# A decoder layer's shared expert computed by four blocks at a time, with routing, the first convolution head and the load of x reordered

### What does this kernel compute?

```python
x = layernorm(x + attn(x))          # 16 heads; keys and values masked to 32 positions of 128
x = layernorm(x + xattn(ctx, ctx, x))  # per head: causal convolution of k*v by FFT, times q, summed
x = layernorm(x + ffn(x))
def ffn(x):                          # E = 16 experts, I = 176, the shared expert has SI = 352
    scores = sigmoid(x @ gate_w.T)
    topv, topi = top_k(scores, 2)
    topv = topv / topv.sum(-1, keepdims=True)
    y = mlp(x, sw1, sw2, sw3)        # shared: (silu(x @ sw1.T) * (x @ sw3.T)) @ sw2.T
    for each expert e: y += mlp(x, w1[e], w2[e], w3[e]) * weight_of(e)
    return y
```

### What was edited?

The shared expert takes four blocks at once: weights are stationary, 512 columns move, in twelve units (four groups of blocks, three pieces of the 352 hidden features, `SP_`). Products thus come out transposed. They are gated by VectorE, split into three bfloat16 parts by ScalarE and VectorE, and the down projection runs on these parts in bfloat16; the transposes fall away. Ranks and counts use sums of one-hot rows per set of blocks. The exponentials of the first twelve blocks' gate scores move from GpSimd's power to ScalarE; the weights follow from them without the former reciprocal of each score. In the first convolution head, products with the context come one step earlier on GpSimd, both convolutions stand ahead of the last transpose of x1, and ScalarE copies an earlier block first. x lies position-major in DRAM, so that each partition reads one run of 4 KB per load, and ScalarE issues two loads later. `stay_busy` adds matmuls whose results nobody reads in three of TensorE's waits. Renamed semaphores and buffer declarations are left out below.

```diff
...
-                sp.dma_start(xall[:, q * 4:q * 4 + 4, :], x_v[:, q * 4:q * 4 + 4, :]).then_inc(xall_in[q], 16)
+                sp.dma_start(xall[:, q * 4:q * 4 + 4, :], x[:, q * 4:q * 4 + 4, :]).then_inc(xall_in[q], 16)
...
+            def load_parts(b):
+                g = b // BG
                 sp.wait_ge(parts_ready, b + 1)
-                if not (known(b) and b < RING):
-                    sp.wait_ge(sa_done, b - RING + 1)
-                sp.dma_start_transpose(xp[k][:, :, :], parts[:, one(b), 0:PARTS].rearrange("p o d -> p (o d)")
-                                       ).then_inc(xp_in[k], 16)
+                if g >= 2:
+                    sp.wait_ge(sa_done, 3 * (g - 1))
+                sp.dma_start_transpose(xq[g % 2][:, b % BG, :, :], parts[:, one(b), 0:PARTS].rearrange("p o d -> p (o d)")
+                                       ).then_inc(shp_in[g % 2], 16)
...
+            for b in range(BG, 2 * BG):
+                load_parts(b)
+            for k in range(W2_PARTS):
+                r = slice(k * E // W2_PARTS, (k + 1) * E // W2_PARTS)
+                sp.dma_start(w2s[:, r, :, :], w2[:, r, :, :]).then_inc(w2_in, 16)
+            for b in range(2 * BG, B):
+                load_parts(b)
...
+            def stay_busy(out, square, n):
+
+                for k in range(n):
+                    pe.matmul(out, square, square, start=True, stop=True)
+            pe.wait_ge(pick_zero, 1)
+            stay_busy(p_o[:, 0:P], pick[:, 0, 0, :], 22)
             queries(0)
...
+            stay_busy(p_y[:, P:2 * P], ident, 4)
             pe.wait_ge(pick_done, 1)
...
             convolve(0, 0, 0)
+            turn_x1(B - 2, 0)
             pe.wait_ge(shifted_ready, B)
             pe.wait_ge(p_ready, B)
             pe.wait_ge(res_ready, B)
+            convolve(0, 1, 0)
             turn_x1(B - 1, 1)
-            convolve(0, 1, 0)
+            pe.wait_ge(attn_ready, B)
+            stay_busy(p_o[:, 2 * P:3 * P], ident, 9)
...
+            def shared_up(u, lo=0, hi=12):
+
+                g, k = u // 3, u % 3
+                first, n = SP_[k]
+                if lo == 0:
+                    pe.wait_ge(shp_in[g % 2], 16 * BG * (g // 2 + 1))
+                    if u == 0:
+                        pe.wait_ge(prod_done, 2 * HEADS)
+                    elif u == 1:
+                        pe.wait_ge(logit_ready, HEADS)
+                        pe.wait_ge(x2T_ready, HEADS)
+                    else:
+                        pe.wait_ge(sh_ready, u - 1)
+                steps_up = [(q, c, m) for q in range(3) for c in range(C) for m in range(2)]
+                for q, c, m in steps_up[lo:hi]:
+                    last = pe.matmul(p_pair[u % 2][m][0:n, :], sw13s[:, c, m * SI + first:m * SI + first + n],
+                                     xq[g % 2][:, :, q * C + c, :], start=(q == 0 and c == 0), stop=(q == 2 and c == C - 1))
+                if hi == 12:
                     last.then_inc(sa_done, 1)
...
+                last = pe.matmul(p_rank[:, lo * TOP:hi * TOP, :], cstb[:, B_STRI:B_STRI + P], hot[:, lo * TOP:hi * TOP, :],
+                                 start=(g == 0), stop=False)
+                if hi < HEADS:
+                    pe.matmul(p_rank[:, hi * TOP:NB, :], cstb[:, B_ONES:B_ONES + P],
+                              hsum[:, g:g + 1, :].to_broadcast([P, NB - hi * TOP, E]), start=False, stop=False)
+                for n in range(lo * TOP, hi * TOP - 1):
+                    last = pe.matmul(p_rank[:, n + 1:hi * TOP, :], cstb[:, B_ONES:B_ONES + P],
+                                     hot[:, n:n + 1, :].to_broadcast([P, hi * TOP - 1 - n, E]),
+                                     start=False, stop=(n == NB - 2))
+                return last
...
+                if g < len(HOT_SETS) - 1:
+                    return pe.matmul(p_count, cstb[:, B_ONES:B_ONES + P], hsum[:, g, :], start=(g == 0), stop=False)
+                for n in range(HOT_SETS[g][0] * TOP, NB):
+                    last = pe.matmul(p_count, cstb[:, B_ONES:B_ONES + P], hot[:, n, :], start=False, stop=(n == NB - 1))
...
-            rank_of(0)
+            pe.wait_ge(ffn_in, 16 * 2)
+            shared_up(0, 0, 1)
...
+            rank_of(0)
+            shared_up(0, 1, 2)
...
+            rank_of(1)
+            shared_up(0, 2, 5)
+            turn_x2(HEADS - 1, 1)
+            score(HEADS - 2, 0)
             rank_of(2)
+            for g in range(3):
+                count_of(g)
             score(HEADS - 1, 1)
+            shared_up(0, 5, 8)
             rank_of(3)
...
+            count_of(4).then_inc(rank_done, 1)
+            shared_up(0, 10, 12)
+
+            def shared_down(g):
+                last_g = g == B // BG - 1
+
+                def block(i, ks):
+                    for k in ks:
+                        lo, n = SP_[k]
+                        u = 3 * g + k
+                        pe.wait_ge(sparts_ready, u + 1 if u < SU - 1 else SU + i // 2)
+                        for q in range(3):
+                            last = pe.matmul(p_z[i // 2][:, i % 2 * D:(i % 2 + 1) * D],
+                                             shp[u % SLOTS_H][0:n, q, i * S:(i + 1) * S], sw2s[0:n, k, :],
+                                             start=(k == 0 and q == 0), stop=(k == 2 and q == 2))
+                    return last
+                if g >= 1:
+                    pe.wait_ge(z0_ready, 2 * g - 1)
+                if not last_g:
+                    block(0, range(3))
+                    block(1, range(3)).then_inc(z_done, 1)
+                    if g >= 1:
+                        pe.wait_ge(z0_ready, 2 * g)
+                    block(2, range(3))
+                else:
+                    block(0, (0, 1))
+                    pe.wait_ge(z0_ready, 2 * g)
+                    block(2, (0, 1))
+                    block(0, (2,))
+                    block(1, range(3)).then_inc(z_done, 1)
+                    block(2, (2,))
+                block(3, range(3)).then_inc(z_done, 1)
...
-            steps(pe, shared, first=4, last=4, ways=RING)
+            for u in range(1, SU):
+                shared_up(u)
+                if u >= 4 and u % 3 == 1:
+                    shared_down(u // 3 - 1)
+            shared_down(B // BG - 1)
+            pe.wait_ge(sh_ready, SU + 1)
...
+                        v.tensor_reduce(hsum[:, g, :], hot[:, n, :].rearrange("p n e -> p e n"), AX.X, ALU.add
+                                        ).then_inc(hot_ready, 1)
...
+            def mult(u, r, i=0):
+                n = SP_[u % 3][1]
+                v.wait_ge(ssil_ready, u + 1 + i)
+                if u > 0:
+                    v.wait_ge(srest_ready, u)
+                v.tensor_tensor(p_mult[i][0:n, r], ssil[0:n, r], p_pair[u % 2][1][0:n, r], ALU.mult).then_inc(sh_ready, 1)
+
+            def share_rest(u, r, i=0):
+                n = SP_[u % 3][1]
+                v.wait_ge(shigh_ready, u + 1 + i)
+                if u > 0:
+                    v.wait_ge(sparts_ready, u)
+                v.tensor_tensor(p_left[i][0:n, r], p_mult[i][0:n, r], shp[u % SLOTS_H][0:n, 0, r], ALU.subtract
+                                ).then_inc(srest_ready, 1)
+
+            def share_low(u, r, i=0):
+                n = SP_[u % 3][1]
+                v.wait_ge(smid_ready, u + 1 + i)
+                v.tensor_tensor(shp[u % SLOTS_H][0:n, 2, r], p_left[i][0:n, r], shp[u % SLOTS_H][0:n, 1, r], ALU.subtract
+                                ).then_inc(sparts_ready, 1)
+
+            def shared_z(g):
+                for k in range(2):
+                    b = g * BG + 2 * k
+                    v.wait_ge(z_done, 2 * g + k + 1)
+                    v.tensor_tensor(z0[:, b:b + 2, :], p_z[k].rearrange("p (b d) -> p b d", b=2), x2all[:, b:b + 2, :], ALU.add
+                                    ).then_inc(z0_ready, 1)
+
+            whole = slice(0, BG * S)
+            halves = [slice(0, BG * S // 2), slice(BG * S // 2, BG * S)]
...
+            def shared(u):
+                if u == SU - 1:
+                    for i in range(2):
+                        share_rest(u, halves[i], i)
+                    for i in range(2):
+                        share_low(u, halves[i], i)
+                    shared_z(B // BG - 1)
                     return
+                share_rest(u, whole)
+                if u >= 4 and u % 3 == 1:
+                    share_low(u, whole)
+                if u + 1 == SU - 1:
+                    for i in range(2):
+                        mult(u + 1, halves[i], i)
+                else:
+                    mult(u + 1, whole)
+                if u >= 4 and u % 3 == 1:
+                    shared_z(u // 3 - 1)
+                else:
+                    share_low(u, whole)
 
...
+            v.wait_ge(back_done, HEADS)
+            mult(0, whole)
+            places(1)
...
-            a.wait_ge(xall_in[1], 16)
+            a.wait_ge(xall_in[2], 16)
             load_x(1)
+            a.wait_ge(xall_in[3], 16)
...
```

(167 more changed lines are left out.)

90 lines of the change are left out of this document (24 added, 66 removed).

### What does the profiler show before the change?

One profiled execution on the slowest core, in us unless ns is written; L12 is line 12 of the kernel. 1 busy time (PEld: TensorE's weight loads), 2 busy tenths in 40 slices (PEclk: granted clock), 3 DMA queues, 4 the chain that ended last, 5 costly groups with the idle time before them and its releaser, 6 DMA issues.

```text
span 405.1 us, 7049 instructions
## 1 busy us (share of the span) xinstructions
PE 354.5 (87%) x2125; PEld 259.7 (64%) x2125; DVE 217.8 (54%) x622; ACT 175.9 (43%) x497; POOL 224.0 (55%) x358
## 2 busy tenths in 40 slices
PE   0789999899859999999998999996999999997670
PEld 0365578799737877888885777763666666664220
DVE  1910478788617777778756342222555555553080
ACT  0212445566532344433562222221677767765053
POOL 6300578677636666776527877760345445544182
PEclk9989999999969999999996999998999999998897
DMA  6950089811135344544232499647999889762693
GB/s 225 331 180 2 0 320 364 315 41 39 40 94 131 96 118 115 126 125 122 69 66 55 118 252 244 186 158 94 167 175 173 173 173 170 179 143 80 216 317 104
DMA packets 88907, 61.76 MB, mean 152 GB/s; under 512 B 60344, under 2 KB 82280, under 8 KB 88872
## 3 DMA queue, kind: packets, MB, share of 16 engines
q1 hardware_dynamic: 80472, 35.34, 39.0%
q0 software_dynamic: 6736, 22.84, 16.3%
q10 hardware_dynamic: 1664, 3.15, 2.2%
HBM read 22.48 MB, written 26.24 MB: 120 GB/s over the span
## 4 chain that ended last, share of the span: by engine, by line
PE 59%; POOL 15%; DMA 12%; issue 6%; DVE 4%; ACT 2%; SPq 1%; ACTq 0%; POOLq 0%
POOL xsd L1666 7%; PE p_t L859 7%; PE p_o L715 7%; PE p_k L837 6%; PE p_qs L837 6%; PE p_k L697 3%; DMA x1d<-x1r 3%; DMA xp<-xsd 3%; PE p_k L698 3%; PE p_k L699 3%; DMA xall<-in_x_dram 2%; PE p_qs L847 2%; PE p_k L574 2%; PE p_qs L616 2%; PE p_qs L647 2%
## 5 line engine op out<-in xcount | busy, mean ns | idle before, releaser
L1673 POOL DMA_INDIRECT ypd<-room,idw x47 | 45.1, 960 | 58.8 <-ACT room L1455 58.8
L859 PE MATMUL p_t<-roomy 88*128 x282 | 39.4, 276 | 1.5 <-ACT room L1455 1.5
L1666 POOL DMA_INDIRECT xsd<-w13room,pos x32 | 31.0, 967 | 9.7 <-issue 8.5
L1564 POOL TENSOR_TENSOR room<-ctxr 128x768 f32<-128x768 f32 x16 | 27.3, 1706 | 8.3 <-PE p_k L699 8.1
L1506 POOL TENSOR_TENSOR kbd<-shared_room,cst 128x512 f32<-128x512 f32 x16 | 16.7, 1049 | 25.2 <-ACT shared_room L1301 21.3
L859 PEld LDWEIGHTS p_t<-roomy 88*128 88x128 bf16 x282 | 26.6, 98 | 6.2 <-issue 2.3
L745 PE MATMUL p_qs<-sw13s,xp 128*128 128x352 bf16 x96 | 30.1, 324 | 0.0
L745 PE MATMUL p_k<-sw13s,xp 128*128 128x352 bf16 x96 | 30.0, 324 | 0.0
L837 PE MATMUL p_k<-w13room,xp 128*128 x144 | 26.4, 321 | 3.7 <-DMA xp<-xsd 3.2
L837 PE MATMUL p_qs<-w13room,xp 128*128 x138 | 25.2, 320 | 1.8 <-DMA xp<-xsd 1.1
L820 PE MATMUL p_o<-sw2s,shT 128*128 128x256 f32 (+1 forms) x96 | 24.1, 388 | 0.6 <-ACT shT L1431 0.6
(11 more groups left out here) (255 smaller groups left out, 908.9 us busy)
## 6 DMA issues: line engine op xcount, KB each, us to landing
xsd<-room POOLq DMA_DIRECT2D x3, 2352.0 KB, 15.2
w13room<-ypd SPq DMA_DIRECT2D x16, 256.0 KB, 5.6
ctxr<-in_ctx_dram SPq DMA_DIRECT2D x16, 192.0 KB, 3.0
w13room<-in_w_dram SPq DMA_DIRECT2D x16, 176.0 KB, 3.1
xsd<-room POOLq DMA_DIRECT2D x1, 2156.0 KB, 27.8
xall<-in_x_dram SPq DMA_DIRECT2D x4, 512.0 KB, 10.4
w13room<-in_xT_dram ACTq DMA_DIRECT2D x4, 512.0 KB, 5.1
toe<-kerd SPq DMA_DIRECT2D x16, 128.0 KB, 3.3
```

Of the source, the lines that this page charges most:

```text
L859: last = pe.matmul(p_ye, hp[j][:, q, k, :], w2s[:, bass.ds(e, 1), k, :].rearrange("p o n -> p (o n)"), start=(q == 0 and k == 0), stop=(q ...
L1564: last = g.tensor_tensor(part(o, 0, oc, (HB, 3), (1, HB)), part(k, 0, kc, (0, 3), (1, HB)), part(k, 0, kc, (B, 3), (1, HB)), ALU.mult)
L1666: g.indirect_dma_start(xsd, bass.IndirectOffsetOnAxis(pos[:, n:n + 1], 0), parts32[:, b, :], None).then_inc(scattered[k], 16)
L1673: g.indirect_dma_start(ypd, bass.IndirectOffsetOnAxis(idw[:, t, 0:1].bitcast(U32), 0), ys[k][:, :], None).then_inc(ys_stored[k], 16)
```

### How fast was the old version?

| what | value |
| --- | --- |
| measured time, median of 3 | 404.97 us (404.41 to 408.01) |
| the profiled execution: its time, its span | 406.98 us, 405.1 us |
| busy TensorE, VectorE, ScalarE, GpSimd | 354.5, 217.8, 175.9, 224.0 us |
| mean granted TensorE clock | 0.959 |
| granted clock 20 to 31 us, when the chosen rows are gathered | 0.84 |
| chain of waits, shares of the span | TensorE 59%, GpSimd 15%, DMA 12% |
| scatters of GpSimd (L1666), 32 | 31.0 us busy, 967 ns each |

### Faster or slower?

Faster: a run takes 4.8% less time than it did.

The changed kernel takes 386.73 us (median of 4 runs, 385.78 to 387.53), the kernel before beside it 405.28 us: a ratio of 0.9521, 95% interval 0.9479 to 0.9563. In a second comparison, of six and eleven runs, it was 387.26 against 406.42 us, ratio 0.9525 (0.9497 to 0.9554). Ratios leave out executions over 1.5% above the fastest of their kernel (390.98 and 390.45 us, both without the unread products); medians and spans from lowest to highest hold every execution. The profiled execution took 387.50 us, its span is 385.7 us, its mean granted clock 0.979.

What follows compares the result with a forecast made beforehand. Scatters behind the gate weights and TensorE's shared expert, ending at about the same time, were taken to set the order. From 405 us, 11 there, 4 at the first head and 2 at the start gave 388 us, range 382 to 395.

Steps and rivals of the forecast that it cites:

- 11 were predicted: Between last gate score and experts' first tile: first scatter at about 219 us, 11 us earlier; shared expert shortened as well.
- unchanged as predicted: Expert tiles behind the first one: the prediction claimed no change in their time.
- The shared expert, 47 us for 55: Shared expert on TensorE: upper half 31 us, lower 16 us, no transposes, so 47 us instead of 55.
- a sum that does not close: End of the shared expert on TensorE: near 262 us, with cheaper ranks ahead and some 3 us of operand waits.
- cheaper ranks: Ranks ahead of the shared expert on TensorE: cheaper, helping it end near 262 us; no size of their own.
- What the weights wait for: Behind the last gate score on GpSimd: weights take about 3 us, including a 1.4 us power, so scatters wait for slots.
- The first head, 4 us predicted: First convolution head: convolutions in TensorE's wait, last x1 copy no longer ahead; VectorE starts about 116.5 instead of 120.49 us.
- The start, 2 us predicted: Gather at the start: about 7 us at full clock instead of 8.83; with the faster x load, 2 us.

### Why the prediction came out, and which of its steps did not

**The main cause, foreseen.** The time fell mainly because two works that ended together behind the last convolution head both became shorter: the gate weights that hold back the scatters, and the shared expert on TensorE. When GpSimd's power on the last scores starts, the profiled execution of the changed kernel is 8.8 us ahead of the one before, and 19.1 us when the experts' first tile starts: 10.3 of the 19.4 us by which it is shorter arise in between; 11 were predicted. From VectorE's step on the last score to the first scatter it is 5.2 us instead of 15.7. With the former weights put back, the kernel took 395.95 us instead of about 387, and TensorE, through with the shared expert at 254.2 us, waited 12.46 us for the first tile's rows. With the new weights alone in the kernel before, the time was 400.94 us against 406.35: the scatters were issued by 259.7 us, and TensorE computed the shared expert until 272.1. The one alone is caught by the other. The tiles behind take 128.5 us where they took 128.8, unchanged as predicted.

**The shared expert, 47 us for 55, foreseen in size, its end by a sum that does not close.** Products of 512 columns every 0.22 us and a group's down projection in 3.95 us make 31 and 16 us. From the last rank (about 206.4 us) to its end at 255.06 TensorE takes 48.6 us, gaps included. The prediction had it end at 262; but 273.4 less 8 and with 3 us of waits is 268, and the 6 us between were left to cheaper ranks, without a size. Without the 6.4 us gained ahead of the last head it did end at about 261.4, for more reasons than the ranks: they and fewer products among them gave some 2.8 us up to the last score, and a stretch at 1.2 GHz fell away, in which the kernel before took 6.2 us for a block instead of 3.44. It ends just ahead of what the scatters allow: the first tile then waits 2.11 us for its rows. No run changed the shared expert alone; that it was needed rests on the run with the new weights alone.

**What the weights wait for, a step that missed.** The prediction said the slots would now hold the scatters back. The slots are ready at 209.37 us, the weights at 209.88: the last weights take 3.9 us, not 3. The power over 8 columns takes 1.66 us where a share of 8 in 32 was reckoned as 1.4, and the reciprocal of four columns 1.27 us where a proportional share of 2.90 for sixteen would be 0.7. The effect is half a microsecond.

**The first head, 4 us predicted.** With the former order there the kernel took 391.41 us, 4.2 to 4.7 us more, and VectorE's first products came 4.0 us later. The prediction gave only the order as the reason: the convolutions run in TensorE's wait, and the last copy of x1 no longer comes behind them. The other part is the clock: behind a wait of 3.90 us the first convolution takes 3.6 us, placed in that wait 1.9.

**The start, 2 us predicted, for a reason that fell.** The prediction had the gather, 8.83 us in the kernel before at a granted clock of 0.84, run at full clock in the changed kernel, in about 7 us. The part of the change that could bring this, the unread products, did not. Side by side, the kernel without these products is as fast as with them, ratios to the kernel before 0.9528 (0.9490 to 0.9566) and 0.9525 (0.9497 to 0.9554), and the gather takes 7.14 and 7.17 us; in an earlier comparison it was 0.9573 (0.9538 to 0.9609) without them. A difference of up to about 2 us is not excluded. The gather took 7.14 us also in a kernel whose start is that of the kernel before, without such products: 8.83 was that of one of the two executions profiled with this start. What the start did gain comes with the load of x and its order: the step that completes the importance of the positions starts at 14.4 to 15.2 us in all six profiles with the new load, at 16.0 and 16.1 in the two with the old. The layout and the order of the loads were not tried apart. Of the 3.1 us by which the profiled execution is ahead when the gather ends, 1.9 are left at the end of attention; in both traces the chain of waits there runs through stores of x1 to DRAM that take some 6 to 7 us while the zero fill of the scatter buffer is under way. That this fill holds them back was not tried. That 1.9 us are near the 2 predicted is luck: in the other execution with the old start, whose gather took 7.14 us, attention's last projection starts at 107.98 us, and in the four profiles with the new start and the unread products at 106.75 to 108.46, on average 0.4 us earlier.

**What was left out of the sum.** At VectorE's first products of the first head the changed kernel is 6.4 us ahead, at those of the last head still 6.4 (194.64 against 201.00 us); at the start of GpSimd's power on the last scores it is 8.8. In between, the first set's ranks no longer stand ahead of the last head's transposes on TensorE, the other sets need fewer products, and 5 products of the shared expert stand ahead of the last score where 12 stood. That these are the cause is read from the timelines; no run changed them alone. The prediction mentioned cheaper ranks, for the end of the shared expert, but gave them no term in its sum. This gain made up for what the start did not bring: 386.73 us against 388 predicted is in part two misses that cancel.

### What carries over to other kernels?

Where two engines end a stage together, look for what each would do if the other were faster: here the new weights alone brought 5.4 us, the rest of the change without them 10.4, and both together 18.6 to 19.2. A long operation on a slow engine behind the last input is best split, the early blocks done while later ones are still coming. Before paying for busywork that is to hold a clock, profile several executions: a low clock at one place of one trace may be gone in the next, as it was for the gather here (8.83 us in one profile, 7.14 in another).

### What did the runs show of the hardware?

A power on GpSimd costs by the column and has a fixed part: 5.44 us for 128x32, 2.90 for 128x16, 2.31 for 128x12, 1.66 for 128x8, 1.27 for 128x4 (1.03 in another run), 0.55 for 128x1. An estimate from the first two is 0.16 us a column and some 0.4 us besides. A multiplication of 128x24 takes 0.24.

The granted clock falls at different places in executions of the same instructions. The gather at the start took 8.83 us in one profile and 7.14 us in another with the same code there, and in two profiles of the changed kernel the second group of queries took 1.98 and 2.68 us. The Trainium skill's page "TensorE: Matmul & The Clock Gate" (Part 1, "What's actually happening") says that the number of slow matmuls at the start varies between runs of the same kernel, and advises against fitting a model to one count; these rows agree, 1.98 and 2.68 us for the same products. Two windows of the second profile of the changed kernel show it, with 44 records of unread products among the 45 of the first (columns: stretch, its length, busy PE, PEld, DVE, ACT and POOL with counts, granted clock, DMA share, GB/s):

```profile
0.00:10.00 10.00, 6.94 (x45) 6.78 (x45) 3.28 (x14) 0.00 (x0) 6.38 (x12) 1.00 0.73 260
10.00:20.00 10.00, 8.14 (x16) 3.20 (x17) 7.53 (x40) 2.55 (x3) 4.05 (x7) 0.84 0.98 329
```

TensorE was busy for 6.94 of the first 10 us, nearly all with products that nobody reads, and the clock of the next 10 us was still only 0.84, part of them at 1.2 GHz, while the changed kernel's first profile, with the same products, and the kernel without them had 1.00 there.
